# A graph network of four layers in fp32: zero products early on TensorE, the first group loaded in three pieces, and a new order of work

**Profiler page.** One profiled execution on the slowest core, in us unless ns is written; L12 is line 12 of the kernel. 1 busy time (PEld: TensorE's weight loads), 2 busy tenths in 40 slices (PEclk: granted clock), 3 DMA queues, 4 the chain that ended last, 5 costly groups with the idle time before them and its releaser, 6 DMA issues.

```text
span 150.8 us, 2702 instructions; the slowest of 8 cores (148.8 to 150.8 us)
## 1 busy us (share of the span) xinstructions
PE 125.7 (83%) x805; PEld 110.1 (73%) x805; DVE 95.6 (63%) x332; ACT 82.1 (54%) x189; POOL 81.8 (54%) x159
## 2 busy tenths in 40 slices
PE   0876789469999999999999999999999999992510
PEld 0444538248988998889998889998879998981400
DVE  3106767685789756746983587854548666687561
ACT  3224913176587498946058882465688058550702
POOL 8100754740475957097669818747345876424523
PEclk9999999995999999999999999999999999999655
DMA  2899993000000000000000000000001000100012
GB/s 35 240 293 273 342 338 152 2 0 0 9 0 0 0 4 0 2 0 4 0 0 0 0 4 0 0 0 4 4 0 70 2 0 4 70 0 0 2 70 70
DMA packets 2178, 7.52 MB, mean 50 GB/s; under 512 B 498, under 2 KB 883, under 8 KB 1523
## 3 DMA queue, kind: packets, MB, share of 16 engines
q1 hardware_dynamic: 2164, 7.36, 15.1%
HBM read 6.31 MB, written 1.05 MB: 49 GB/s over the span
## 4 chain that ended last, share of the span: by engine, by line
PE 55%; issue 14%; POOL 12%; DVE 6%; ACT 6%; DMA 5%; SPq 1%; DVEq 0%; POOLq 0%
POOL rstd L1160 5%; DMA inputs<-in_inputs 5%; PE ps_n L381 4%; PE ps_n L383 4%; PE ps_n L382 4%; PE ps_r L381 4%; PE ps_r L383 3%; PE ps_r L382 3%; PE ps L441 3%; PE ps L487 2%; ACT x L781 2%; PE ps L448 2%; PE ps L430 1%; DVE logit L896 1%; PE ps L407 1%
## 5 line engine op out<-in xcount | busy, mean ns | idle before, releaser
L1160 POOL TENSOR_TENSOR rstd<-var,half 128x4 f32<-128x4 f32 (+1 forms) x20 | 19.0, 951 | 20.6 <-DVE var L856 19.0
L381 PE MATMUL ps_n<-h_hi,w_hi 128*128 128x256 f32 x72 | 21.1, 293 | 0.0
L383 PE MATMUL ps_n<-h_hi,w_lo 128*128 128x256 f32 x72 | 20.5, 285 | 0.0
L382 PE MATMUL ps_n<-h_lo,w_hi 128*128 128x256 f32 x72 | 20.5, 285 | 0.0
L781 ACT ACTIVATE x<-res,shift,rstd 128x128 f32<-128x128 f32 x38 | 15.7, 487 | 5.4 <-POOL shift L1166 5.2
L381 PEld LDWEIGHTS ps_n<-h_hi,w_hi 128*128 128x128 f32 x72 | 13.7, 190 | 0.5 <-issue 0.4
L382 PEld LDWEIGHTS ps_n<-h_lo,w_hi 128*128 128x128 f32 x72 | 13.6, 189 | 0.2
L383 PEld LDWEIGHTS ps_n<-h_hi,w_lo 128*128 128x128 f32 x72 | 13.6, 189 | 0.0
L1188 POOL TENSOR_TENSOR h_lo<-h,h_hi 128x512 fp32r<-128x512 f32 x3 | 3.9, 1309 | 13.2 <-ACT h_hi L715 13.2
L841 DVE BATCH_NORM_STATS2 stats<-res 128x6 f32<-128x128 f32 x48 | 10.7, 281 | 0.4
L381 PE MATMUL ps_r<-h_hi,w_hi 128*128 128x264 f32 x32 | 10.0, 311 | 0.4 <-DVE w_lo L833 0.4
(11 more groups left out here) (267 smaller groups left out, 406.3 us busy)
## 6 DMA issues: line engine op xcount, KB each, us to landing
inputs<-in_inputs SPq DMA_DIRECT2D x4, 1024.0 KB, 14.5
staging<-in_conv SPq DMA_DIRECT2D x1, 1152.0 KB, 11.9
out<-x SPq DMA_DIRECT2D x3, 256.0 KB, 2.0
staging<-in_gates SPq DMA_DIRECT2D x1, 576.0 KB, 14.1
matrices<-in_matrices SPq DMA_DIRECT2D x1, 256.0 KB, 8.1
out<-x SPq DMA_DIRECT2D x2, 128.0 KB, 1.8
w<-in_w SPq DMA_DIRECT2D x1, 64.0 KB, 2.1
inputs<-in_mask SPq DMA_DIRECT2D x1, 8.0 KB
```

The lines of the kernel that those rows point to most:

```text
L381: pe.matmul(ps, wh, hi, start=start, stop=False)
L382: pe.matmul(ps, wh, lo, start=False, stop=False)
L383: return pe.matmul(ps, wl, hi, start=False, stop=stop)
L1160: pool.tensor_tensor(rstd[i][:, c], var[i][:, c], half[:, 0:b - a], ALU.pow).then_inc(s_rstd[i], 1)
```

**Starting point.**

- time, median of 3 runs: 152.72 us (152.17 to 153.31)
- time of the profiled execution: 152.62 us
- its span, slowest core (all cores): 150.8 us (148.8 to 150.8)
- TensorE busy: 125.7 us, 83%
- VectorE busy: 95.6 us, 63%
- ScalarE busy: 82.1 us, 54%
- GpSimd busy: 81.8 us, 54%
- copy of a group's inputs, issue to landing, median: 14.5 us
- granted TensorE clock, mean of each core: 0.917 to 0.954

**Reference program.**

```python
x = layernorm(x + attention(x, nodemask, adj, W0))     # softmax(mask((x W0) x^T * adj)) x
x = layernorm(x + adj @ (x @ W1) + b1)
x = layernorm(x + gru_block(x))
x = layernorm(x + relu((d adj d) @ (x @ W3^T + b3)))   # d = degree ** -0.5
...
def gru_block(x):
    h = relu(bn1(conv1(x^T)))
    x_conv = relu(bn2(conv2(h)) + x^T)^T               # 17 taps along the features
    s = x @ w_se.T + b_se                              # 3 columns
    A = exp(-dist(s, s)) * adj
    x_nmp = A @ relu(x @ w_msg.T + b_msg)
    gi, gh = concat(x_conv, x_nmp) @ w_ih.T + b_ih, x @ w_hh.T + b_hh
    r, z = sigmoid(gi_r + gh_r), sigmoid(gi_z + gh_z)
    return (1 - z) * tanh(gi_n + r * gh_n) + z * x
```

**Patch.** Group 0 is loaded in three pieces, XT with ADJ, then X, then ADJT, each with a semaphore of its own. The first weight, the mask, the rows and the vectors are copied from ScalarE's queue. Eight products of a zeroed 128x128 tile with itself, whose result nobody reads, are put among TensorE's first operations; the tile is zeroed first. The spreading of the mask stands behind the first products now and uses another bank for its third part. The low parts of the odd taps' weights move from VectorE to GpSimd. The order of calls on all four engines is new, at the beginning above all; the diff shows the first lines of each list.

```diff
-FIRST_OF_SUMS = SUM_A
+FIRST_ON_POOL = ODD_A
...
-            return (ps_2, ps_h, ps_n, ps_z)[g]
+            return (ps_2, ps_h, ps_1, ps_z)[g]
...
+        s_first_scores, s_first_x, s_first_adjt = sem("s_first_scores"), sem("s_first_x"), sem("s_first_adjt")
+        s_first = {XT: s_first_scores, ADJ: s_first_scores, X: s_first_x, ADJT: s_first_adjt}
...
-        def loaded(eng, g):
-
-            eng.wait_ge(s_in[g], 16)
+        def loaded(eng, kind, g):
+
+            eng.wait_ge(s_in[g] if g else s_first[kind], 16)
...
-            if i < FIRST_OF_SUMS:
+            if i < FIRST_ON_POOL:
                 eng.wait_ge(s_wlo, i + 1)
             else:
-                eng.wait_ge(s_wlo_pool, i - FIRST_OF_SUMS + 1)
+                eng.wait_ge(s_wlo_pool, i - FIRST_ON_POOL + 1)
...
+            def load_part(g, first, last):
+                sp.dma_start(inputs[:, g, first:last + 1, :].rearrange("p k c -> p (k c)"),
+                             inputs_d[g * P:(g + 1) * P, first * W:(last + 1) * W]).then_inc(s_first[last], 16)
...
-            sp.dma_start(mask_row, mask_d).then_inc(s_mask_in, 16)
-            sp.dma_start(rows_in[:, :], rows_d).then_inc(s_rows_in, 16)
-            sp.dma_start(w0[:, :], w0_d).then_inc(s_w0, 16)
-            load(0)
+            load_part(0, XT, ADJ)
+            load_part(0, X, X)
+            load_part(0, ADJT, ADJT)
             sp.dma_start(matrices[:, 0:4 * P], matrices_d[:, 0:4 * P]).then_inc(s_matrices, 16)
             sp.dma_start(staging[:, 0:U_IH_CONV * P], conv_d).then_inc(s_conv_w, 16)
-            sp.dma_start(vecs[:, :], vecs_d).then_inc(s_vecs, 16)
             sp.dma_start(matrices[:, 4 * P:4 * P + SE], matrices_d[:, 4 * P:4 * P + SE]).then_inc(s_w_se, 16)
             load(1)
...
+            def spin():
+
+                pe.wait_ge(s_ones, 1)
+                pe.matmul(ps_n[:, 0:P], vr[:, 0:P], vr[:, P:2 * P], start=True, stop=True)
...
-                if a == FRONT[1][0]:
+                if a < Q:
...
-                        if g == 0:
-                            pe.wait_ge(s_mask, GROUPS)
...
-            spread_mask(0); spread_mask(1); spread_mask(2); spread_rows(); spread_mask(3); interp(0, 2); interp(2, 4)
-            scores(0, 2); scores(2, 4); turn_prob(0, 2); attend(0, 2); turn_prob(2, 4); attend(2, 4); interp(4, 8)
-            aggregate(0, 2); aggregate(2, 4); weigh1(0, 2); weigh1(2, 4); scores(4, 8); interp(8, 12); turn_x2(0)
-            centred_weights(); scores(8, 12); turn_prob(4, 8); conv1(0); attend(4, 8); message(0); taps(0, 0, 4)
-            taps(0, 4, 6); turn_prob(8, 12); taps(0, 6, 10); attend(8, 12); turn_v(0); aggregate(4, 8); interp(12, 16)
-            taps(0, 10, 16); weigh1(4, 8); scores(12, 16); distance(0); taps(0, 16, 26); aggregate(8, 12)
-            turn_prob(12, 16); pass_messages(0); attend(12, 16); weigh1(8, 12); turn_x2(1); gates_x(0, 4); conv1(1)
...
+            interp(0, 2); spin(); interp(2, 4); spread_mask(0); scores(0, 2); scores(2, 4); spin(); spread_mask(1)
+            spin(); spin(); spin(); spin(); turn_prob(0, 2); spread_mask(2); spread_rows(); attend(0, 2)
+            turn_prob(2, 4); spread_mask(3); spin(); attend(2, 4); aggregate(0, 2); aggregate(2, 4); weigh1(0, 2)
+            weigh1(2, 4); interp(4, 8); spin(); scores(4, 8); centred_weights(); interp(8, 12); turn_x2(0); conv1(0)
+            scores(8, 12); message(0); turn_prob(4, 8); taps(0, 0, 4); attend(4, 8); taps(0, 4, 6); taps(0, 6, 10)
+            turn_v(0); turn_prob(8, 12); taps(0, 10, 16); attend(8, 12); distance(0); aggregate(4, 8); taps(0, 16, 26)
+            interp(12, 16); pass_messages(0); weigh1(4, 8); gates_x(0, 4); scores(12, 16); aggregate(8, 12)
...
+            def fetch():
+
+                act.dma_start(w0[:, :], w0_d).then_inc(s_w0, 16)
+                act.dma_start(mask_row, mask_d).then_inc(s_mask_in, 16)
+                act.dma_start(rows_in[:, :], rows_d).then_inc(s_rows_in, 16)
+                act.dma_start(vecs[:, :], vecs_d).then_inc(s_vecs, 16)
...
-            take_mask(0); take_mask(1); take_inter(0, 2); take_mask(2); take_inter(2, 4); exps(0, 2); take_probT(0, 2)
-            high_parts(CONV1); exps(2, 4); high_parts(EVEN_A); take_probT(2, 4); take_rows(); high_parts(EVEN_B)
-            high_parts(ODD_A); high_parts(ODD_B); take_mask(3); take_agg(0, 2); take_inter(4, 8); take_agg(2, 4)
...
+            fetch(); take_inter(0, 2); take_mask(0); take_inter(2, 4); exps(0, 2); take_probT(0, 2); exps(2, 4)
+            take_probT(2, 4); high_parts(CONV1); take_mask(1); high_parts(EVEN_A); take_rows(); take_mask(2)
+            take_mask(3); take_agg(0, 2); high_parts(EVEN_B); high_parts(ODD_A); high_parts(ODD_B); take_agg(2, 4)
+            take_inter(4, 8); take_x2T(0); shift_x2T(0); take_inter(8, 12); high_parts(SUM_A); take_h1(0); exps(4, 8)
...
-            masked_keys(); centre_matrix(); logits(0, 2); logits(2, 4); degrees(0); low_parts(CONV1); residual0(0, 2)
-            low_parts(EVEN_A); residual0(2, 4); moments(0, 0, 2); moments(0, 2, 4); norm0(0, 2); norm0(2, 4)
-            low_parts(EVEN_B); residual1(0, 2); residual1(2, 4); moments(1, 0, 2); moments(1, 2, 4); norm1(0, 2)
-            norm1(2, 4); logits(4, 8); low_x2T(0); logits(8, 12); low_h1(0); take_emb(0); residual0(4, 8)
-            moments(0, 4, 8); low_parts(ODD_A); bias_msg(0); degrees(1); residual0(8, 12); take_centred(); sum_h1(0)
...
+            degrees(0); masked_keys(); logits(0, 2); logits(2, 4); residual0(0, 2); residual0(2, 4); moments(0, 0, 2)
+            moments(0, 2, 4); norm0(0, 2); norm0(2, 4); residual1(0, 2); residual1(2, 4); moments(1, 0, 2)
+            centre_matrix(); moments(1, 2, 4); norm1(0, 2); norm1(2, 4); low_parts(CONV1); low_parts(EVEN_A)
+            low_parts(EVEN_B); low_x2T(0); logits(4, 8); low_h1(0); bias_msg(0); take_emb(0); logits(8, 12)
+            residual0(4, 8); moments(0, 4, 8); sum_h1(0); degrees(1); conv_odd(0); residual0(8, 12); moments(0, 8, 12)
...
+                pool.memset(vr[:, :], 0.0).then_inc(s_ones, 1)
                 pool.memset(one_row[:, :].bitcast(F32), 1.0).then_inc(s_one_row, 1)
                 for tile in (h_hi, h_lo):
                     pool.memset(tile[:, :, :, :].bitcast(F32), 0.0).then_inc(s_zero, 1)
                 pool.memset(vl[:, :, :], 0.0).then_inc(s_ones, 1)
-                pool.memset(vr[:, :], 0.0).then_inc(s_ones, 1)
...
-            root_norm(1, 0, 2); root_norm(1, 2, 4); tap_sums(SUM_A); tap_sums(SUM_B); distance_rows(0)
-            root_norm(0, 4, 8); low_parts(SUM_A); low_sum(0); bias_x1(4, 8); root_norm(0, 8, 12); low_parts(SUM_B)
...
+            tap_sums(SUM_A); tap_sums(SUM_B); root_norm(1, 0, 2); root_norm(1, 2, 4); distance_rows(0); low_parts(ODD_A)
+            low_parts(ODD_B); low_parts(SUM_A); root_norm(0, 4, 8); low_sum(0); low_parts(SUM_B); bias_x1(4, 8)
+            low_parts(GATES_A); low_parts(GATES_B); low_parts(GATES_C); root_norm(0, 8, 12); conv_cross(0)
```

More of the change, by code:

```diff
@@ L402, in interp @@
                     pe.wait_ge(s_w0, 16)
-                loaded(pe, a // Q)
+                loaded(pe, XT, a // Q)
                 free(pe, s_res0, front(earlier(bank0, FRONT, a)))
@@ L425, in attend @@
             def attend(a, b):
-                loaded(pe, a // Q)
+                loaded(pe, X, a // Q)
                 pe.wait_ge(s_probT, front(b))
@@ L433, in aggregate @@
             def aggregate(a, b):
-                loaded(pe, a // Q)
+                loaded(pe, ADJT, a // Q)
                 free(pe, s_res1, front(earlier(bank1, FRONT, a)))
-                if a == FRONT[1][0]:
+                if a < Q:
                     pe.wait_ge(s_mask, GROUPS)
@@ L627, in _ @@
-            taps(0, 4, 6); turn_prob(8, 12); taps(0, 6, 10); attend(8, 12); turn_v(0); aggregate(4, 8); interp(12, 16)
-            taps(0, 10, 16); weigh1(4, 8); scores(12, 16); distance(0); taps(0, 16, 26); aggregate(8, 12)
-            turn_prob(12, 16); pass_messages(0); attend(12, 16); weigh1(8, 12); turn_x2(1); gates_x(0, 4); conv1(1)
-            gates_nmp(0, 4); gates_conv(0, 4); taps(1, 0, 2); taps(1, 2, 4); message(1); taps(1, 4, 12); taps(1, 12, 18)
-            turn_v(1); turn_y(0, 4); taps(1, 18, 22); distance(1); taps(1, 22, 26); aggregate(12, 16); pass_messages(1)
@@ new lines, in _ @@
+            interp(12, 16); pass_messages(0); weigh1(4, 8); gates_x(0, 4); scores(12, 16); aggregate(8, 12)
+            gates_nmp(0, 4); turn_x2(1); gates_conv(0, 4); conv1(1); weigh1(8, 12); turn_prob(12, 16); message(1)
+            attend(12, 16); taps(1, 0, 2); taps(1, 2, 4); taps(1, 4, 12); taps(1, 12, 18); turn_v(1); turn_y(0, 4)
+            taps(1, 18, 22); distance(1); gates_x(4, 8); pass_messages(1); taps(1, 22, 26); aggregate(12, 16)
+            turn_x2(2); gates_nmp(4, 8); gates_conv(4, 8); conv1(2); weigh3(0, 4); weigh1(12, 16); message(2)
@@ L637, in _ @@
+            aggregate3(0, 4); taps(2, 0, 6); taps(2, 6, 10); turn_v(2); taps(2, 10, 12); taps(2, 12, 16); distance(2)
```

(78 more changed lines are left out.)

**Outcome.** Run time went up by 2.1%.

| | before | after |
|---|---|---|
| time, median | 152.62 us (152.17 to 153.31, 4 runs) | 155.99 us (155.8 to 156.51, 4 runs) |
| ratio to before | | 1.0213 (95% interval 1.0183 to 1.0243) |
| spans of the 8 cores | 148.8 to 150.8 us | 152.3 to 154.6 us |
| granted clock, mean of each core | 0.917 to 0.954 | 0.960 to 0.970 |

A few executions, with the cores of one die at a lower clock or over 1.5% longer than the fastest of their kernel, are left out of all times and ratios in this document.

A forecast was written before the change was run, and what follows sets the result against it. TensorE's full stretch from 60 to 132 us was taken as fixed, so its beginning counts. Gains of 3 + 2.5 + 1 + 1.5 = 8 us, less 1 us for GpSimd, took 152.7 to 145.7 us, range 142.5 to 149.5.

The forecast's parts named there:

- The full stretch: From 60 to 132 us TensorE is full, 71.58 us busy of 72; that work doesn't shrink, only its beginning moves.
- The start, a gain of 3 us: Group 0's copy before the first product: a first piece of 512 KB cuts 7.08 us to 4.5 to 5; 3 counted.
- The mask, 1 us of loss: At the start, the mask's product stands ahead of the scores, so of 4 us won 3 are counted.
- The zero products, a gain of 2 to 3 us: Early on TensorE, they fill idle gaps against the half-speed clock and could give back 2 to 3 us, 2.5 summed.
- The half speed "until about 24 us": TensorE at the start: ran at half speed until about 24 us, making some ten us of the chain's products slow.
- The second dip of the clock, a gain of 1 us: Granted clock of 0.74 from 36 to 40 us, costing 1 to 1.5 us; a denser start may shorten it, 1 counted.
- The order, a gain of 1 to 2 us before the first convolution: On VectorE, weight parts no longer stand between the first normalizations: 1 to 2 us before the first convolution, 1.5 summed.
- 1 us for the subtractions on GpSimd: Taken off the gain: GpSimd now does weight subtractions amid its normalizations, a loss of 1 us.
- The way to a slower kernel that was named: GpSimd's subtractions ahead of graphs 4 to 8's roots delay TensorE over 8 us: about 155 us; slower by over 1%, 0.06.

**Why the prediction was wrong.**

The forecast was 145.7 us; the kernel took 155.99 against 152.62 before, a ratio of 1.0213.

**The main cause.** The change moved the five one-row products that spread the mask and the rows out of the time in which TensorE waits for the first inputs, and put them, with the zero products, into the chain that follows: 4.17 us and 3.60 us of TensorE on the slowest core, out of the 14 us in which TensorE never pauses. From the first real product to the first aggregate of layer 2 the time grew from 11.9 to 18.0 us (medians of the cores), and every other stretch stayed or got shorter. With it the small copies went to ScalarE's queue, where mask and first weight arrive too late for the mask's products to stand in front. When both were put back, the mask's products in front and the small copies on the first queue, with the zero products and all other parts of the change kept, the kernel took 150.78 us, 0.9847 of the kernel before (0.9821 to 0.9872). From the first real product to the first aggregate it then took 12.2 us. With the mask's products put back alone the ratio was 1.0041: that stretch was 11.6 us, but the late mask held the first real product back to 11.0 us, against 6.8 in the changed kernel. The small copies put back alone were not tried.

**The full stretch only shifts: right.** From the first tap to the last product of the gates it took 96.6 us before and 96.4 after, and the end took 16.1 and 16.3 us. The whole change is decided before the first tap.

**The start, a gain of 3 us: too large.** The step that failed was that half of the copy takes half of the time. The piece of 512 KB took 5.4 to 6.8 us from its issue on the eight cores, and the whole 1,024 KB had taken 7.08 us. The first weight, 64 KB on the other queue, took 7.00 us on the slowest core, against 2.1 before, and came last: on all eight cores the first real product waited for it, some 0.2 us longer than VectorE for the piece. The first real product came 2.0 us earlier. The Trainium skill, DMA: Bandwidth & Descriptors, section Issuing engines are not separate DMA queues, says that copies from different engines run on the same 16 DMA engines and interleave; the traces agree, with 2.1 and 7.00 us for the same copy.

**The mask, 1 us of loss: mis-sized by a factor of four.** The forecast saw that the mask's product stands ahead of the scores and counted one. There are five such products, each ahead of a link of the chain, and they are 4.17 us of it. From the first real product to the first transpose of probabilities the time grew from 4.6 to 8.4 us, and from there to the first product of attention and x from 1.2 to 2.6. The zero products have a part in the first of these: without them it was 5.6 us.

**The zero products, a gain of 2 to 3 us: wrong in sign.** They were said to fill gaps, but in a fixed order a product with no wait delays what is ready behind it. Without them the kernel took 154.47 us, ratio 1.0089 against 1.0213. And they didn't bring the clock: the products over a 128x512 block took 1.91 us at 30.21 us on the slowest core, where the kernel before took 1.02 at 25.78. Products of real data in their place changed nothing (156.07 us, ratio 1.0199). The Trainium skill, TensorE: Matmul & The Clock Gate, section Part 1, says that the half rate is the default and that activity releases it. In the changed kernel's trace 14.9 us of products without a pause (core 5), one-row products among them, did not release it. With the one-row products in front it had been released by the first product of attention and x, on all 8 cores with the zero products and on 7 of 8 without. There the zero products did no harm that shows (ratio 1.0041 with them, 1.0078 without, intervals that overlap). The half speed "until about 24 us", from which the gain was worked out, was that of one core, the slowest. On the other seven cores of the kernel before the clock had risen by the first product of attention and x, at 14 to 16 us, and fallen again by the next such four.

**The second dip of the clock, a gain of 1 us: the dip went, but not by the zero products.** The eight products of attention and x of graphs 4 to 8 took 1.89 to 2.05 us on the eight cores before and 1.05 after, and 1.05 without the zero products, too. In the new order these eight stand behind the first taps. Which part of the order did it was not tried.

**The order, a gain of 1 to 2 us before the first convolution: mostly not there.** The step that failed was that the convolution comes sooner by as much as VectorE's weight subtractions had taken between the first normalizations. From the first aggregate of layer 2 to the first tap (the first product of the 17-tap convolution), the order and the second dip together gave 0.3 us (16.1 us before, 15.8 after), where 1.5 and 1 us were forecast, less 1 us for the subtractions on GpSimd. With the mask's products in front and the small copies back it was 0.9 us (15.2). Inside this stretch the time from the first aggregate to the first transpose of x2 grew from 6.5 to 9.2 us, for two reasons that the traces show. VectorE's normalized x came 1.0 us later; with ScalarE's weight copies moved behind the second aggregate, 0.5 us of that came back. And TensorE, which had waited for x, now reached the transpose 1.9 us after x was there. Its list had become longer there: the products x W0 of graphs 4 to 8, 1.0 to 1.9 us, had filled its wait ahead of the first aggregate before and now stand in front of the transpose. Putting them back alone was not tried. The first convolution then follows the transposes at once, which gives the time back.

**The way to a slower kernel that was named** was GpSimd's subtractions in the first group. The kernel did get slower, but not by this way: GpSimd has the same list of work in the kernel of 150.78 us.

**What to carry to other kernels.**

On an engine with a fixed order, ask of each instruction that is moved what the engine was waiting for at the old place and what waits for it at the new one: 4 us of small products were free beside a copy and stood in the chain behind it. The products x W0 of graphs 4 to 8 went the same way, out of a wait and in front of something that was due. Filler that is meant to raise a clock goes where the engine waits anyway, and its effect is read from the durations of real products behind it. A small copy that starts the chain did better here ahead of the bulk on the same queue than beside it on another one: the mask test started at 2.5 us and not at 5.0 to 7.3.

**What the runs showed that was not expected.**

- Small copies beside bulk copies on a second queue were slow: 64 KB of weights took 7.00 us, against 2.1 ahead of the bulk, and the test of the mask, 8 KB, started at 5.0 to 7.3 us instead of 2.5.
- TensorE's clock had risen by the first product of attention and x on 38 of 40 cores (five kernels, 0.68 to 0.78 us for four products) where the one-row products stood ahead of the full ones, and on 0 of 24 (three kernels, 1.22 or 1.23 us) where they stood among them, although TensorE was busy without a pause for 14.9 us in the changed kernel. Whether the one-row products themselves decide, the start of the full ones or the waits between them was not tried apart.
- The windows' clock column shows 1.00 from 8 to 20 us of the kernel after, where four products take 1.22 us and not 0.68. At the start of a trace the durations have to be read, not that column.
- A lower median span is not a lower time: without the zero products the median core ended at 149.9 us, but one, whose products over a 128x512 block still took 1.91 us at 31.8 us, ended at 152.8.
